# Four PSUM banks in one ring, half of the turned-row copies on VectorE, and the x transfers ahead of the y wait

### What was edited?

The ring of the 78 hooks becomes all four banks, and the two halves of the turned rows take their bank from it, in the order in which TensorE meets them. The second half of each tile's turned rows is copied by VectorE (`tensor_copy`) instead of ScalarE: VectorE waits for the turned half in its own stream, after the side steps of the loop's second hook, copies, releases the bank and counts `probT_kept` up. In `next_hats` the part that loads the x tile stands ahead of the part that waits for TensorE and loads the y tile. The places of the steps are written out as lists (`*_AT`) instead of worked out from anchors; each step keeps the hook that it had. `MULTIPLY_AT` names the point at which VectorE issues each multiplication; its values are those that the loop had.

```diff
+MULTIPLY_AT = [-1] + list(range(HALVES - 1))
+RING = ("pt", "pv", "3a", "3b")
+KEEP = ("act", "dve")
...
+def placed(first, at, hooks):
+
+    return [[first + n for n, h in enumerate(at) if h == hook] for hook in range(hooks)]
...
-EXPERTS_A_PLACES = placed([(EARLY_EXPERTS, 0), (EXPERT_STEPS, 34)], X_HOOKS)
+EXPERTS_A_AT = [0, 1, 2, 4, 5, 7, 8, 9, 11, 12, 14, 15, 17, 18, 19, 21, 22, 24, 25, 26, 28, 29, 31, 32]
+EXPERTS_A_PLACES = placed(EARLY_EXPERTS, EXPERTS_A_AT, X_HOOKS)
...
             for step in places[n]:
-                take(("pv", "3a", "3b"), claims(thread, l, step))
+                take(RING, claims(thread, l, step))
         for a, first in enumerate((0, ATTENTION2_AT)):
             i, r = divmod(n - first, 3)
             if r == 0 and 3 <= i < NT + 3:
-                take(("pv", "3a", "3b"), [("pv", a, i - 3)])
+                take(RING, [("pv", a, i - 3)])
+            if r < 2 and 2 <= i < NT + 2:
+                take(RING, [("turned", a, i - 2, r)])
...
             def next_hats(m, n):
 
-                if n + SLOTS < HALVES:
-                    sp.wait_ge(sem("hat_used"), at(m, HALVES, n + 1))
-                    load_hy(m, n + SLOTS)
                 k = n // 2
                 if n % 2 and k + 2 < TAPS:
                     sp.wait_ge(sem("hat_ready"), at(m, HALVES, n + 1))
                     load_hx(m, k + 2)
+                if n + SLOTS < HALVES:
+                    sp.wait_ge(sem("hat_used"), at(m, HALVES, n + 1))
+                    load_hy(m, n + SLOTS)
...
                 def turn(j, h):
-                    claim("pt")
+                    bank = SHARED["turned", a, j, h]
+                    claim(bank)
...
-                    if 2 <= j < NT + 2:
+                    if KEEP[1] == "act" and 2 <= j < NT + 2:
                         keep_turned(j - 2, 1)
...
             def attention(m, a, side, early=nothing):
+
+                def keep_turned(j, h):
+                    dve.wait_ge(sem("prob_T"), inst(m, a, 2 * NT, 2 * j + h + 1))
+                    if h == 0:
+                        dve.wait_ge(sem("pv"), inst(m, a, NT, j + 1))
+                    to = prT[j % 2][:, 4 * h:4 * h + 4, :].rearrange("p a b -> p (a b)")
+                    bank = SHARED["turned", a, j, h]
+                    released(dve.tensor_copy(to, psum[bank]), bank)
+                    dve.drain().then_inc(sem("probT_kept"), 1)
...
                     side(3 * j + 1)
+                    if KEEP[1] == "dve" and 2 <= j < NT + 2:
+                        keep_turned(j - 2, 1)
```

More of the change, by code:

```diff
@@ L152, in shared_banks @@
             for step in places[n]:
-                take(("pt", "pv", "3a", "3b"), claims(thread, l, step))
+                take(RING, claims(thread, l, step))
     for n in range(X_HOOKS):
@@ L777, in turn @@
                 def turn(j, h):
-                    claim("pt")
+                    bank = SHARED["turned", a, j, h]
+                    claim(bank)
                     for t in range(4):
-                        last = pe.transpose(psum["pt"][:, t * P:(t + 1) * P], pr[j % 3][:, (4 * h + t) * P:(4 * h + t + 1) * P], ident)
+                        last = pe.transpose(psum[bank][:, t * P:(t + 1) * P], pr[j % 3][:, (4 * h + t) * P:(4 * h + t + 1) * P], ident)
                     last.then_inc(sem("prob_T"), 1)
@@ L1046, in keep_turned @@
                     to = prT[j % 2][:, 4 * h:4 * h + 4, :].rearrange("p a b -> p (a b)")
-                    released(act.activation(to, psum["pt"], ACT.Copy), "pt")
+                    bank = SHARED["turned", a, j, h]
+                    released(act.activation(to, psum[bank], ACT.Copy), bank)
                     act.drain().then_inc(sem("probT_kept"), 1)
@@ L1052, in attention @@
                     side(3 * j)
-                    if 2 <= j < NT + 2:
+                    if KEEP[0] == "act" and 2 <= j < NT + 2:
                         keep_turned(j - 2, 0)
@@ L1272, in sampling @@
                 for n in range(HALVES):
-                    if n + 1 < HALVES:
-                        multiplied(n + 1)
+                    for later_half in range(1, HALVES):
+                        if MULTIPLY_AT[later_half] == n:
+                            multiplied(later_half)
                     side(UNITS + 2 * n)
@@ L1388, in attention @@
                         dve.drain().then_inc(sem("prob_biased"), 1)
+                    if KEEP[0] == "dve" and 2 <= j < NT + 2:
+                        keep_turned(j - 2, 0)
                     early(3 * j + 1)
                     side(3 * j + 1)
+                    if KEEP[1] == "dve" and 2 <= j < NT + 2:
+                        keep_turned(j - 2, 1)
                     early(3 * j + 2)
```

25 lines of the change are left out of this document (16 added, 9 removed).

### What did one profiled run look like?

How to read it: one execution, slowest core, us unless ns; L and a number is a source line. 1 busy time by engine, 2 the same in 40 slices (tenths; PEclk the granted TensorE clock), 3 DMA queues, 4 the chain that set the end, 5 groups by cost and what they waited for, 6 DMA issues and landing times.

```text
span 2926.4 us, 36546 instructions
## 1 busy us (share of the span) xinstructions
PE 2368.4 (81%) x12672; PEld 1738.2 (59%) x12672; DVE 1429.6 (49%) x3543; ACT 1343.8 (46%) x1784; POOL 93.8 (3%) x87
## 2 busy tenths in 40 slices
PE   4677787778978888787888888887897888977958
PEld 2555565566656665665656666566665666655646
DVE  2345345564446535465444644456453653455352
ACT  2135163426473365625565264742747337543323
POOL 0000000000000000000000000000000000000000
PEclk8889998989999999999999999998999999998979
DMA  8603600440005200170002600044000530000000
GB/s 276 140 1 87 152 1 7 119 113 1 1 37 137 73 1 8 53 174 13 1 15 80 145 8 1 29 108 109 1 1 37 136 67 1 1 8 1 1 8 8
DMA packets 106607, 157.88 MB, mean 54 GB/s; under 512 B 14896, under 2 KB 88720, under 8 KB 105872
## 3 DMA queue, kind: packets, MB, share of 16 engines
q1 hardware_dynamic: 104544, 142.39, 19.4%
q10 hardware_dynamic: 1840, 12.71, 1.1%
HBM read 126.76 MB, written 28.28 MB: 53 GB/s over the span
## 4 chain that ended last, share of the span: by engine, by line
PE 51%; ACT 16%; DVE 12%; ACTq 7%; issue 5%; DVEq 3%; DMA 3%; SPq 2%; PEld 0%; POOL 0%; PEldq 0%; POOLq 0%
PE pair L820 10%; PE pair L830 10%; PE pair L788 7%; PE pair L670 4%; ACT L1077 4%; ACT L1061 4%; ACTq L1063 4%; PE pair L657 3%; ACT dist L1047 3%; PE pair L780 3%; DMA prob<-hats 3%; ACTq L1078 3%; PE pair L603 2%; PE pair L617 2%; PE pair L796 2%
## 5 line engine op out<-in xcount | busy, mean ns | idle before, releaser
L670 PE MATMUL pair<-dist,thirds 128*128 128x256 f32 (+6 forms) x1440 | 315.6, 368 | 79.4 <-DVE dist L1267 71.7
L788 PE MATMUL pair<-vt,dist 128*128 128x128 f32 x2048 | 274.7, 291 | 90.5 <-ACT hiddenA L1077 45.3
L670 PEld LDWEIGHTS pair<-dist,thirds 128*128 128x128 f32 x1440 | 262.3, 209 | 136.9 <-DVE dist L1267 61.9
L788 PEld LDWEIGHTS pair<-vt,dist 128*128 128x128 f32 x2048 | 259.8, 205 | 118.1 <-issue 108.3
L830 PEld LDWEIGHTS pair<-wtsb,hiddenB 128*128 128x128 f32 x2048 | 251.8, 194 | 78.3 <-issue 50.5
L1077 ACT ACTIVATE hiddenB<-pair,wtsb 128x512 f32<-128x512 f32 x256 | 175.7, 687 | 257.0 <-PE pair L820 251.8
L820 PE MATMUL pair<-tnTB,wtsb 128*128 128x512 f32 x512 | 267.5, 617 | 30.4 <-ACT hiddenB L1077 26.8
L830 PEld LDWEIGHTS pair<-wtsa,hiddenA 128*128 128x128 f32 x2048 | 250.6, 194 | 67.7 <-issue 60.5
L820 PE MATMUL pair<-tnTA,wtsa 128*128 128x512 f32 x512 | 277.1, 634 | 9.8 <-ACT hiddenA L1077 6.2
L1077 ACT ACTIVATE hiddenA<-pair,wtsa 128x512 f32<-128x512 f32 x256 | 176.0, 687 | 223.4 <-PE pair L820 213.1
L1404 DVE SCALAR_TENSOR_TENSOR tokC<-pair,cwb,tokC 128x128 f32<-128x128 f32 x512 | 144.3, 345 | 262.6 <-PE pair L830 260.7
(11 more groups left out here) (193 smaller groups left out, 2923.8 us busy)
## 6 DMA issues: line engine op xcount, KB each, us to landing
dist<-hats SPq DMA_DIRECT2D x576, 128.0 KB, 3.3
prob<-hats SPq DMA_DIRECT2D x288, 128.0 KB, 3.4
hats<-dist SPq DMA_DIRECT2D x40, 512.0 KB, 2.7
ximg<-x SPq DMA_DIRECT2D x8, 512.0 KB, 3.8
result<-xo ACTq DMA_DIRECT2D x8, 512.0 KB, 3.9
hats<-prob SPq DMA_DIRECT2D x5, 608.0 KB, 15.0
late_sb<-late ACTq DMA_DIRECT2D x1, 2737.5 KB, 12.5
wtsa<-wa ACTq DMA_DIRECT2D x1, 2056.0 KB, 18.5
```

What stands on the lines that cost most here:

```text
L670: last = pe.matmul(pair[0][:, a:b], z[k // 3 % 2][:, c, k % 3, :], rhs(a, b), start=bank not in opened, stop=final, skip_group_check=True)
L788: last = pe.matmul(psum[bank][:, 0:P], prT[j % 2][:, t, :], vt[:, t, :], start=(t == 0), stop=(t == NT - 1))
```

### How long did it take before?

| what | us |
|---|---|
| median of 3 runs | 2925.54 (2924.77 to 2934.96) |
| the profiled execution: time | 2928.26 |
| the profiled execution: span from its first to its last instruction | 2926.4 |
| mean granted TensorE clock (1 is 2.4 GHz) | 0.938 |

### What happened to the run time?

The edit saved 6.1% of the run time.

The changed kernel takes 2751.98 us (median of 4 runs, 2747.54 to 2755.53), the kernel before beside it 2929.7 us (4 runs, 2924.77 to 2934.96): a ratio of 0.9392, interval 0.9367 to 0.9418. Forecast were 2740 us and a gain of 188 us.

What follows compares the result with a forecast made beforehand. TensorE, busy for 81% of the span, was taken to bound the kernel, with 558 us idle to win back. 70 + 70 + 10 + 18 + 0 + 20 = 188 us off 2928.3 gave 2740 us, range 2680 to 2840.

Steps and rivals of the forecast that it cites:

- The ring and the second copy, with experts: First attentions of the second to eighth images: both TensorE waits, for a gelu and for ScalarE's copy, go; 7 x 10 = 70 us.
- The rival in which the wait moves: In the attentions the first half waits for the gelu behind the exponential; half of 168 us stays, 2824 us; chance 0.15.
- The second attentions: Third to seventh images: 11.9 us of bank or copy waits and 2 us of slow-clock work go, 14 us each, 70 us.
- The eighth image: Its second attention, without hat rows: longest wait 6.1 us plus half the other bank waits, less 1.5; 10 us.
- The attentions without experts: First image's two and second image's second: the wait for the copy alone goes, 6 us each, 18 us.
- The rival "slower": VectorE's in-order copy holds back row maximum, exponential and gelu; ring gains nothing, 128 copies cost 88 us, 3016 us; chance 0.04.
- The x transfers: Samplings of eight images: x transfers issued 2.7 us earlier, ahead of y transfers, gain 2.5 us each, 20 us.
- The sign of being wrong, y tiles as releasers of the multiplication: In the samplings: VectorE's multiplication waiting for y tiles would show the forecast wrong; no size given.
- The stretch without a front: Ninth period, no rows turned: four direct followers wait 4.8 us against 3.4; counted 0, with 3 us to either side.
- The clock did not fall: Rival: bank changes bring first attentions' clock from 1.00 to 0.93, costing 36 us in seven images, 2776 us; chance 0.04.

### Why was the prediction right or wrong?

**The ring and the second copy, with experts: right.** Both waits of the earlier trace rows went, with the mechanism and nearly the size forecast: 10.7 us for each of seven first attentions instead of 10, the rest from busy time that was not counted (1.5 us in the sixth image). That the first half, next in the chain, would not stand in the regular turns was right too; the one wait left, 0.9 us, is a second half's, in the loop's first turns, which the prediction had left out. The rival in which the wait moves did not come: the chain stays inside the turn. The runs with one part alone add what the prediction did not say, that neither part would have done it.

**The second attentions: right, 5 us too much.** In the sixth image 12.1 us of bank waits went (11.9 forecast), 4.2 us of busy time (half of 4 forecast), and the later final sum, 4.0 to 5.5 us, took some back; the price of VectorE's longer stream was left out. The five images gain 13.0 us each, not 14. **The eighth image** gained 14.7 us, since all its bank waits went, where I had kept half of them beside the longest.

**The attentions without experts: wrong.** The failed step is "With two banks the halves follow each other, and two engines copy them side by side. 6 us each: **18 us**". The first half of it was right, and the ring alone gives 18.9 us. The second was not: VectorE's copy was costed at nothing by its busy share in two attentions with experts, where TensorE has `hidden` and `outputs` between the turned half and the `weigh` that needs it. Without them that cover is gone, and `weigh` stands for the copy and, in its longest waits, for whatever is ahead of it in VectorE's stream: 3.6, 8.4 and 10.8 us in all. The rival "slower" started from the same fact, that VectorE runs its stream in order, but had the copy hold back the work behind it; here the work ahead holds back the copy. I had let it decide by the amount of VectorE's work in a turn; it decided by the place of that work. Taking VectorE's copy out of these three gives 17 to 20 us back, and putting it in under the old ring costs 14.5, so the copy is the cause. Of the 17 to 20 us, 10 to 11 are idle time of TensorE and 6 to 9 busy time. The lower clock accounts for the busy time: TensorE is busy at 1.2 GHz for 37.5 us in these stretches with VectorE's copies, and for 23.0 and 18.0 in the two executions without them; half of the difference is 7 and 10 us. That the wait there "is for the copy alone" was a misreading as well: in the stretch of the earlier trace rows `weigh` also waited for banks that ScalarE was still reading for the hat rows, and that wait went with the new ring:

```profile
PE pair L788 <- ACT dist L977: 3.2, 2, 1.8
```

**The x transfers: the total near the forecast, the reasoning only in part.** 18.0 us by the stages, 18.5 by the run with the old order, 16 to 35 by the run of this edit alone; forecast 20. The step the prediction described took place: in the sixth image VectorE's waits for x tiles fell from 7.4 to 3.7 us. But the 20 us were to be idle time of TensorE, 2.5 us per image, and the wait that they were read from the earlier trace rows fell by 11.0 us in all, in the sixth image from 6.6 to 6.1:

```profile
PE pair L679 <- DVE dist L1278: 60.7, 53, 5.2
```

The eight samplings summed, before and after:

```profile
sum 683.00, PE 562.62 PEld 428.98 DVE 390.28 ACT 172.14 POOL 33.13; mean PE 70.33 PEld 53.62 DVE 48.78 ACT 21.52 POOL 4.14
```

```profile
sum 665.10, PE 548.75 PEld 418.21 DVE 392.04 ACT 175.99 POOL 33.12; mean PE 68.59 PEld 52.28 DVE 49.00 ACT 22.00 POOL 4.14
```

Of the 18 us TensorE's idle time is 4.0 and its busy time 13.9, mostly work that ran at the higher clock in this execution (busy time at 1.2 GHz: 80 us before, 51 after). The eight other profiled executions with this order do not show that (70 to 91 us at 1.2 GHz). They are idle for 105 to 111 us in the samplings, 10 to 15 less than before, and take 665 to 673 us together. So the order does shorten the samplings, and that these stages come to 18 is luck in part. And the first two samplings gave 7.5 of the 18, more than their share, where I had expected least because the DMA engines are fullest there. The sign of being wrong, y tiles as releasers of the multiplication, came too, nearly all in the first two images: 28.6 us of VectorE's waits, beside 14.6 before. It did not eat up the gain.

The Trainium skill, DMA: Bandwidth & Descriptors, section on queues, rings and completion order, states that each DMA engine consumes a queue's descriptors in ring order. The prediction drew from it that the step would give nothing. That does not follow, since the step changes the order in which the transfers enter the queue. The runs agree with the row: the x tile waited for its issue. The y tiles, issued behind it, land 0.4 us later, which the rule would allow; no run shows that it is the cause.

**The stretch without a front: 5.8 us that I had at 0.** Not its waits but its busy time fell. Its windows before and after:

```profile
2614.30:2926.40 312.10, 238.73 (x1234) 169.19 (x1232) 136.96 (x413) 100.13 (x140) 11.35 (x8) 0.87 0.02 6
```

```profile
2447.40:2753.70 306.30, 231.56 (x1234) 167.49 (x1232) 136.75 (x413) 100.09 (x140) 11.34 (x8) 0.88 0.02 6
```

TensorE's 1234 instructions take 7.2 us less, and its idle time grew by 1.4. All runs with the new ring have 306.3 to 309.2 us there, all with the old one 312.1 to 312.6, so the ring does it. TensorE's busy time at 1.2 GHz falls there from 42 to 32 us, worth at most 5 of the 7.2. Which of its short waits changes the clock was not tried. The waits themselves came as counted: four direct followers, 4.9 us, where 4.8 were forecast.

**The start: 4.8 us lost, not forecast.** I followed the new ring through the attentions and the stretch without a front, and not through the steps that run before the first image, where it puts both halves of the offsets' product on one bank and makes the wait of 2.3 us shown above.

**The clock did not fall.** The Trainium skill, TensorE: Matmul & The Clock Gate, section on a second HAM failure mode, reports a swing for a bf16 kernel that cycles through PSUM banks and in which TensorE idles briefly between groups. No run here shows such a swing in the first attentions: with the longer ring they are granted 1.00 as before, TensorE idling 2.0 of 69.6 us in the sixth image.

### What carries over to other kernels?

Where an engine gets work because it is idle half the time, look less at its share than at what stands ahead of the new instruction in its stream, and at what the waiting engine still has to do meanwhile, in every stretch where the instruction occurs, the poor ones above all. A buffer wait has two cures, a longer ring and a shorter chain before the release; try each alone, since their gains overlap. A longer ring moves every product in it to another bank, so look for two neighbours that now share one, also in the prologue. And compare stages by idle and busy time apart: a stage can get shorter because it happened to run at the higher clock. In a queue that issues in order, let the transfer whose slot is free go ahead of the wait for another slot.

### What did the hardware show that was not expected?

VectorE's copy of 128 x 512 from PSUM takes 692 ns (median of 128), as long as its sum with a second operand (0.69 us), and 0.09 us more than ScalarE's. Adding such a copy 104 times where TensorE has work cost 0.1 us each (15.0 us by the medians, 9.7 by the stages); having it eight times in each of three attentions without that cover cost 17 to 20 us (173.5 against 156.8 and 153.8), 0.7 to 0.8 us each, the lower clock there included.
